# A Mamba-style mixer with two MoE stages on one core: first pair's last convolution tile moved from DVE to POOL, and ACT and DVE reordered in the second pair

## The chip, the cores and the metric

One core of a Trainium2 chip runs the whole kernel in one launch. The metric is the device time in microseconds (us). PE is the matmul engine, DVE, ACT and POOL are the three elementwise engines, SP issues the DMAs. Each engine takes its instructions strictly in program order and waits on semaphores for the others.

## The reference

The kernel computes one decoder layer for x of shape 4 x 256 x 256: a state-space mixer, then an expert layer chosen by token id, then a top-2 mixture of 16 experts, each followed by a residual and a layer norm. Only the mixer matters here.

```python
proj = x @ Win.T                       # x_ssm, z, Bm, Cm, dt_raw
dt = softplus(dt_raw + dt_bias)
xc = silu(causal_conv(x_ssm, conv_w_x))      # 4 taps along time
Bc = silu(causal_conv(Bm, conv_w_b))
Cc = silu(causal_conv(Cm, conv_w_c))
decay = exp(-dt * exp(A_log))
h = decay_t * h + dtx_t * B_t ;  y_t = h . C_t     # scan over 256 steps
y = y * rsqrt(mean(y*y) + 1e-6) * silu(z);  return y @ Wout.T
```

The causal convolution adds, for shifts s = 1, 2, 3, the projection delayed by s times one weight per channel to the projection times the weight of shift 0.

## The kernel before

The 32 heads are worked as 16 pairs. A pair has six tiles of 128 channels by 1024 tokens: tile 0 is x_ssm, tiles 1 to 4 are B and C of the two heads, tile 5 is z. The step for pair n projects pair n and carries pair n-1 through its attention-like part. Steps 0 and 1 (the first and second pair) are written out; a loop runs the other fourteen.

PE's step is twelve pieces j = 0 to 11 (`project(j)`, L881): tile j//2, half j%2, six matmuls of 512 columns each (fp32 split in a high and a low part). Between pieces it takes work on the pair before: `x_to_tokens(0)` after piece 1 and `x_to_tokens(1)` after piece 3 (four transposes, L855), scores 0 and 1 after piece 4, score 2 after piece 6, scores 3 and 4 after piece 7, 5 and 6 after piece 9 (`score(k)`, two matmuls at L895 and two at L896 in PE's records), then `mix` (L911).

ACT copies each finished half out of PSUM with the weight of shift 0 (`copy(j)`, L1389, into `conv`). DVE adds the three other taps of a tile in place, reading the undelayed projection from PSUM (`tap`, L1748: `scalar_tensor_tensor`; a tile of 1024 tokens is four instructions, tile 0 six of half the width). ACT then applies SiLU to the tile (`silu`, L1374) and to z (`z`, L1380). A PSUM bank is free for PE when copy and taps have read it (`half_read`).

For the pair before, POOL writes the logarithms of the decays, batch by batch (`log_decay`, two subtractions at L527 and a mask at L533; for the first pair it first waits for `cum_b`, which comes back through DRAM). ACT takes their exponent (`exp_decay(b)`, L1395), after a table load (L1448). DVE scales the transposed x by dt (`x_scaled`, L1723, into `xs`), and multiplies the scores by the decays (`weigh(k)`, L1732). POOL also splits the next pair's weights (`split`, L515 and L517).

What orders the work is each engine's program. For ACT and DVE it is a table by place: `work[j]` is what ACT does after `copy(j)`, `between[m, i]` what DVE does ahead of tap i of tile m. The waits that matter: score 0 needs `x_scaled(0)` and the SiLU of tiles 0 to 2 of its pair; odd scores need all five SiLUs; score k >= 2 needs `weigh(k-2)`, since two PSUM banks alternate; the taps of tile m need both its copies.

In step 0 POOL turns dt into the decay exponents (L584 and L586), and DVE sums them (`sum_dt`, L1682) and takes dt and the sums by token (`take_dt`, L1690 and L1693).

## Time and profile before

| what | us |
|---|---|
| median of 3 runs (659.62, 659.84, 665.16) | 659.84 |
| the profiled execution's own time | 660.5 |
| its span, first to last instruction | 658.8 |
| PE busy | 626.3 (95%) |
| DVE busy | 534.4 (81%) |
| POOL busy | 476.3 (72%) |
| ACT busy | 453.3 (69%) |

The profiled execution took 660.5 us, 1.7 us more than its span. Busy shares are means over stages with different limits; step 1 of the mixer, where the change lies, is roughly 27 to 56 us of the span.

### The profile page before, as it was taken

Reading aid. Unit: us, or ns where it says so; the run is one execution under the profiler, and the core shown is the slowest. Engines: PE = TensorE matmul, PEld = TensorE weight load, DVE = VectorE, ACT = ScalarE, POOL = GpSimd, SP = SyncE. Lnnn points to the kernel's source line nnn. Section 1 sums busy time; section 2 is a strip of 40 time slices with the busy share of each in tenths; the row PEclk is TensorE's granted clock in tenths of the full one; section 3 lists DMA queues with packets and bytes.
Section 4 is the critical chain, followed back from the end, with each engine's and each line's share of the span. In section 5 each row is a group of like instructions: output and inputs, shape, how many; then the busy total and the mean of one; then the engine's idle time right before and its main releaser. Section 6 shows DMA issues by size and latency. Waiting matters only on the chain.

```text
span 658.8 us, 12050 instructions
## 1 busy us (share of the span) xinstructions
PE 626.3 (95%) x3545; PEld 491.5 (75%) x3545; DVE 534.4 (81%) x858; ACT 453.3 (69%) x742; POOL 476.3 (72%) x456
## 2 busy tenths in 40 slices
PE   7989999999999999999999999999999999989981
PEld 6677888878888888788887888877888877545540
DVE  6999999999999999999999999966972648822245
ACT  3768788797887978878888788786522455423346
POOL 4396989879888798788987989587742564855454
PEclk9999999999999999999999999999999999989995
DMA  4261113111131121211312113032044296359645
GB/s 162 85 260 50 65 50 112 64 48 64 48 112 64 48 72 48 104 64 48 106 43 75 64 48 111 0 129 102 17 110 118 73 252 267 105 148 258 184 115 155
DMA packets 25993, 66.66 MB, mean 101 GB/s; under 512 B 4099, under 2 KB 16899, under 8 KB 23179
## 3 DMA queue, kind: packets, MB, share of 16 engines
q1 hardware_dynamic: 23131, 58.54, 26.5%
q0 software_dynamic: 2832, 7.75, 4.5%
q8 instruction: 15, 0.25, 0.2%
q14 instruction: 15, 0.12, 0.1%
HBM read 58.00 MB, written 9.85 MB: 103 GB/s over the span
## 4 chain that ended last, share of the span: by engine, by line
PE 80%; DVE 8%; POOL 4%; issue 3%; DMA 2%; ACT 1%; another core or an unknown queue 0%; POOLq 0%; ACTq 0%; DVEq 0%
PE ps L881 37%; PE ps L895 9%; PE ps L911 7%; PE ps L896 4%; DVE conv L1748 4%; PE ps L1175 4%; PE ps L813 3%; PE ps L831 3%; PE ps L855 2%; PE ps L1224 2%; POOL conv L754 2%; PE ps L920 1%; PE ps L921 1%; POOL conv L670 1%; PE ps L1048 1%
## 5 line engine op out<-in xcount | busy, mean ns | idle before, releaser
L1748 DVE SCALAR_TENSOR_TENSOR conv<-ps,w_raw,conv 128x506 f32<-128x506 f32 (+3 forms) x352 | 320.5, 933 | 14.7 <-ACT conv L1389 8.4
L881 PE MATMUL ps<-x_hi,w_hi 128*128 128x512 f32 x384 | 158.1, 412 | 3.3 <-DVE x_lo L1669 2.2
L1389 ACT ACTIVATE conv<-ps,w_raw 128x512 f32<-128x512 f32 x160 | 108.2, 687 | 64.0 <-PE ps L881 63.5
L881 PE MATMUL ps<-x_hi,w_lo 128*128 128x512 f32 x384 | 151.3, 394 | 0.0
L881 PE MATMUL ps<-x_lo,w_hi 128*128 128x512 f32 x384 | 150.0, 391 | 0.0
L527 POOL TENSOR_TENSOR decay<-cum_b,cum_tok 128x512 f32<-128x512 f32 (+1 forms) x128 | 103.3, 828 | 9.1 <-DMA cum_b<-cum_scratch 9.1
L881 PEld LDWEIGHTS ps<-x_hi,w_hi 128*128 128x128 f32 x384 | 72.3, 188 | 21.1 <-issue 2.4
L533 POOL TENSOR_TENSOR decay<-decay,mask 128x512 f32<-128x512 f32 x64 | 82.6, 1291 | 5.0
L881 PEld LDWEIGHTS ps<-x_hi,w_lo 128*128 128x128 f32 x384 | 72.0, 188 | 16.8 <-DVE w_lo L1674 0.2
L881 PEld LDWEIGHTS ps<-x_lo,w_hi 128*128 128x128 f32 x384 | 72.4, 189 | 12.7
L1374 ACT ACTIVATE conv<-conv 128x1024 f32<-128x1024 f32 x80 | 79.3, 1059 | 1.5 <-DVE conv L1748 1.5
L895 PE MATMUL ps<-conv 128*128 128x256 f32 x256 | 78.2, 387 | 1.9 <-DVE xs L1723 1.7
L1732 DVE TENSOR_TENSOR decay<-ps,decay 128x384 f32<-128x384 f32 x128 | 67.9, 550 | 9.6 <-PE ps L896 7.7
L542 POOL TENSOR_TENSOR y_all<-z_gate,y_all 128x512 f32 (+1 forms) x32 | 41.9, 1310 | 40.3 <-ACT y_all L1408 40.3
L547 POOL TENSOR_TENSOR y_lo<-y_sq,y_hi 128x512 fp32r<-128x512 f32 x32 | 41.2, 1288 | 27.8 <-ACT y_sq L1401 27.8
L1395 ACT ACTIVATE decay<-decay 128x768 f32<-128x768 f32 x64 | 52.2, 838 | 4.4 <-POOL decay L533 4.4
L896 PEld LDWEIGHTS ps<-conv 128*128 128x128 f32 x256 | 48.6, 190 | 6.6
L517 POOL TENSOR_TENSOR w_lo<-w_raw,w_hi 128x1536 fp32r<-128x1536 f32 x15 | 52.2, 3481 | 1.2
L895 PEld LDWEIGHTS ps<-conv 128*128 128x128 f32 x256 | 43.3, 190 | 10.6 <-issue 5.5
L896 PE MATMUL ps<-conv 128*128 128x128 f32 x256 | 49.2, 274 | 0.0
L911 PE MATMUL ps<-decay,xs 128*64 128x256 f32 (+1 forms) x512 | 48.9, 332 | 0.0
L911 PEld LDWEIGHTS ps<-decay,xs 128*64 128x64 f32 x512 | 31.7, 136 | 14.4 <-issue 3.2
(287 smaller groups left out, 1097.6 us busy)
## 6 DMA issues: line engine op xcount, KB each, us to landing
cum_b<-cum_scratch SPq DMA_DIRECT2D x16, 1024.0 KB, 4.6
w_raw<-in_winT SPq DMA_DIRECT2D x15, 778.0 KB, 4.4
y_all<-in_wgu SPq DMA_DIRECT2D x4, 1408.0 KB, 11.8
late<-in_wdn SPq DMA_DIRECT2D x2, 1408.0 KB
x_scratch<-conv SPq DMA_DIRECT2D x19, 128.0 KB, 4.9
late<-in_woutT SPq DMA_DIRECT2D x1, 2048.0 KB, 8.3
ys_scratch<-y_blk SPq DMA_DIRECT2D x32, 64.0 KB
res_scratch<-conv SPq DMA_DIRECT2D x11, 130.0 KB
```

The costliest lines, as they stand in the source:

```text
L517: pool.tensor_tensor(w_lo[:, par, :], raw, w_hi[:, par, :].bitcast(F32), ALU.subtract).then_inc(S["w_split"], 1)
L527: pool.tensor_tensor(decay[:, 2 * b:2 * b + 2, c:t], cum_b[:, qp, :, b * T + j * P:(b + 1) * T], cum_tok[:, 2 * b + j, bass.ds(q * 2, 2)]. ...
L533: pool.tensor_tensor(diag, diag, mask[:, :].unsqueeze(1).unsqueeze(1).broadcast_to([P, 2, 2, P]), ALU.add).then_inc(S["p_arg"], 1)
L881: mm = pe.matmul(ps[:, tile_bank(n, tile) + hf, :], wp[:, par, w], xp[:, kk, t], start=(i == 0), stop=(i == 5))
L895: pe.matmul(ps[:, 4 + k % 2, 0:T], Bm[:, c0:c0 + P], Cm[:, c0:c0 + T], start=True, stop=True)
L896: pe.matmul(ps[:, 4 + k % 2, T:SC], Bm[:, c1:c1 + P], Cm[:, c1:c1 + P], start=True, stop=True).then_inc(S["s_done"], 1)
L911: mm = pe.matmul(ps[ch, 6 + g, (b % 2) * T + j * P:(b % 2) * T + T], xs[:, 2 * b + j, ch], decay[:, 2 * b + h, c:t], start=(j == 0), stop= ...
L1374: act.activation(conv[:, pp, tile, :], conv[:, pp, tile, :], ACT.Silu).then_inc(S["a_silu"], 1)
L1389: act.activation(conv[:, par, tile, hf * 512:(hf + 1) * 512], ps[:, tile_bank(n, tile) + hf, :], ACT.Copy, scale=w_raw[:, par, tap:tap + 1 ...
L1395: act.activation(d, d, ACT.Exp).then_inc(S["a_decay"], 1)
L1732: dve.tensor_tensor(decay[:, k, :], ps[:, 4 + k % 2, 0:SC], decay[:, k, :], ALU.mult).then_inc(S["v_m"], 1)
L1748: dve.scalar_tensor_tensor(out=o[:, :, s:], in0=u[:, :, 0:T - s], scalar=w_raw[:, par, c:c + 1], in1=o[:, :, s:], op0=ALU.mult, op1=ALU.ad ...
```

## The change

For the first pair alone, the taps of tile 4 leave DVE. ACT copies both halves of that tile out of PSUM a second time, unscaled (`raw`), into a free row of `y_all`. POOL does the three taps of each half as a multiplication into scratch and an addition into `conv`: twelve instructions, each waiting for the one before. They stand on POOL behind the dt work and ahead of the first `log_decay`. PE's banks are freed by `raw`. SP waits for the POOL taps before it starts its loop of loads (that loop overwrites the first pair's weights).

In step 1 ACT does only SiLU 0 and 1 of the first pair at the end of step 0; SiLU 2 and 3 come after copy 1, and SiLU 4, z(1) and the table load after copy 3. DVE does both `x_scaled` behind the taps of tile 0, ahead of tile 1. Some semaphores are merged without a change of order.

```diff
+            sp.wait_ge(S["p_tap"], 4 * (TAPS - 1))
             with sp.Fori(0, (NPAIR - 2) // 2) as k:
...
+            def first_taps():
...
+                m = NCONV - 1
+                o = conv[:, 0, m, :].rearrange("p (b t) -> p b t", b=NB)
+                u = last_raw.rearrange("p (b t) -> p b t", b=NB)
+                for h in range(2):
+                    pool.wait_ge(S["a_copy"], 2 * m + h + 1)
+                    pool.wait_ge(S["a_raw"], h + 1)
+                    b = slice(2 * h, 2 * h + 2)
+                    for s in range(1, TAPS):
...
+                        pool.tensor_scalar(part, u[:, b, 0:T - s], w_raw[:, 0, c:c + 1], None, ALU.mult).then_inc(S["p_tap"], 1)
+                        pool.wait_ge(S["p_tap"], done + 1)
+                        pool.tensor_tensor(o[:, b, s:], o[:, b, s:], part, ALU.add).then_inc(S["p_tap"], 1)
+                        pool.wait_ge(S["p_tap"], done + 2)
...
+            first_taps()
             pool.wait_ge(S["st_cum"], 32)
...
                 def silu(p, pp, tile):
-                    ge(act, S["v_tap"], p * TAP_N + TAP_AT[tile + 1])
+                    if isinstance(p, int) and p == 0 and tile == NCONV - 1:
+                        act.wait_ge(S["p_tap"], 4 * (TAPS - 1))
+                    else:
+                        ge(act, S["v_tap"], p * TAP_N + TAP_AT[tile + 1])
...
-                if mid:
+                if isinstance(n, int) and n == 1:
+                    work[0] += [lambda: z(0)]
+                    work[1] += [lambda: silu(q, qp, 2), lambda: silu(q, qp, 3)]
+                    work[3] += [lambda: silu(q, qp, 4), lambda: z(1)]
+                elif mid:
                     work[0] += [lambda: z(0), lambda: silu(q, qp, 4)]
                     work[1] += [lambda: z(1)]
...
+                    work[8] += [lambda: raw(8)]
+                    work[9] += [lambda: raw(9)]
...
-                    work[1] += [lambda: act.preload_act_table_set("natural_log_exp_and_others")]
+                    work[3 if isinstance(n, int) and n == 1 else 1] += [
+                        lambda: act.preload_act_table_set("natural_log_exp_and_others")]
...
-                    for tile in range(4):
+                    for tile in range(2 if isinstance(n, int) and n == 0 else 4):
...
-                if mid:
+                if isinstance(n, int) and n == 1:
+                    between[1, 0] = [lambda: x_scaled(0), lambda: x_scaled(1)]
+                elif mid:
                     between[0, 5] = [lambda: x_scaled(0)]
```

On ACT, from the end of step 0 (the last three copies of step 0) to the copies around the exponents of step 1, before. L1389 are copies, L1374 SiLUs, L1380 z, L1395 exponents:

```order
L1389 ACTIVATE conv<-ps,w_raw 128x512 [waits u_done] x3
L1453 ACT_TABLE_LOAD
L1374 ACTIVATE conv<-conv 128x1024 [waits v_tap] x4
L1389 ACTIVATE conv<-ps,w_raw 128x512 [waits u_done]
L1380 ACTIVATE z_gate<-ps 128x512 [waits u_done]
L1374 ACTIVATE conv<-conv 128x1024 [waits v_tap]
L1389 ACTIVATE conv<-ps,w_raw 128x512 [waits u_done]
L1380 ACTIVATE z_gate<-ps 128x512 [waits u_done]
L1448 ACT_TABLE_LOAD
L1389 ACTIVATE conv<-ps,w_raw 128x512 [waits u_done] x3
L1395 ACTIVATE decay<-decay 128x768 [waits p_arg] x2
L1389 ACTIVATE conv<-ps,w_raw 128x512 [waits u_done] x2
```

The SiLU of tile 4 stands after copy 0 of step 1 and waits for DVE's taps; copies 2, 3 and 4 follow the table load. The same place now (copies are L1415, SiLUs L1400, z L1406, exponents L1426), from the first raw copy on:

```order
L1420 ACTIVATE y_all<-ps 128x512
L1491 ACT_TABLE_LOAD
L1400 ACTIVATE conv<-conv 128x1024 [waits v_tap] x2
L1415 ACTIVATE conv<-ps,w_raw 128x512 [waits u_done]
L1400 ACTIVATE conv<-conv 128x1024 [waits v_tap] x2
L1415 ACTIVATE conv<-ps,w_raw 128x512 [waits u_done] x2
L1400 ACTIVATE conv<-conv 128x1024 [waits p_tap]
L1406 ACTIVATE z_gate<-ps 128x512 [waits u_done]
L1486 ACT_TABLE_LOAD
L1415 ACTIVATE conv<-ps,w_raw 128x512 [waits u_done]
L1426 ACTIVATE decay<-decay 128x768 [waits p_arg] x2
L1415 ACTIVATE conv<-ps,w_raw 128x512 [waits u_done] x2
```

The SiLU of tile 4 now waits for POOL, and copy 4, both exponents and copy 5 stand behind it.

On POOL, at the same place, before: the two dt instructions, then the first `log_decay`:

```order
L584 TENSOR_TENSOR y_all<-y_all 64x512 [waits a_dt]
L586 TENSOR_SCALAR y_all<-y_all,head_c 64x512 [waits d_dt]
L527 TENSOR_TENSOR decay<-cum_b,cum_tok 128x2x256 [waits ld_cum0,d_dtT,st_cum]
L527 TENSOR_TENSOR decay<-cum_b,cum_tok 128x2x128
L533 TENSOR_TENSOR decay<-decay,mask 128x2x2x128 [waits p_arg]
```

And now (L606 and L608 are the dt instructions, L531 the first subtraction of `log_decay`):

```order
L608 TENSOR_SCALAR y_all<-y_all,head_c 64x512 [waits d_dt]
L595 TENSOR_SCALAR y_all<-y_all,w_raw 128x2x255 [waits a_raw,a_copy]
L597 TENSOR_TENSOR conv<-conv,y_all 128x2x255 [waits p_tap]
L595 TENSOR_SCALAR y_all<-y_all,w_raw 128x2x254 [waits p_tap]
L597 TENSOR_TENSOR conv<-conv,y_all 128x2x254 [waits p_tap]
...
L597 TENSOR_TENSOR conv<-conv,y_all 128x2x253 [waits p_tap]
L531 TENSOR_TENSOR decay<-cum_b,cum_tok 128x2x256 [waits d_dtT,ld_cum0,st_cum,p_tap]
```

Twelve instructions moved in between the dt work and every `log_decay` of the first pair, which also stand ahead of the split of the third pair's weights.

## Rows read from the trace of the kernel before

**Rows 1.** The page, its part on the chain that ended last, by engine.

```profile
PE 80%; DVE 8%; POOL 4%; issue 3%; DMA 2%; ACT 1%; another core or an unknown queue 0%; POOLq 0%; ACTq 0%; DVEq 0%
```

**Rows 2.** Busy us by stretch: PE, PEld, DVE, ACT, POOL; then clock, DMA.

```profile
35.00:40.00 5.00, 3.29 (x18) 2.40 (x16) 4.96 (x8) 4.52 (x6) 4.84 (x6) 1.00 1.00 407
...
57.00:90.00 33.00, 33.00 (x181) 26.73 (x179) 31.28 (x43) 28.23 (x40) 26.66 (x22) 1.00 0.23 81
```

**Rows 3.** Timeline, PE, step 1: start, duration, instructions, idle before and releaser.

```profile
30.54 0.60 PE L855 MATMUL ps<-ident,conv 128*128 128x128 f32 x4
...
32.23 0.50 PE L881 MATMUL ps<-x_hi,w_hi 128*128 128x512 f32 x1 [1.09 <-DVE conv L1748]
...
37.22 0.67 PE L895 MATMUL ps<-conv 128*128 128x256 f32 x2 [0.16 <-DVE xs L1723]
...
39.66 0.67 PE L895 MATMUL ps<-conv 128*128 128x256 f32 x2 [1.55 <-DVE xs L1723]
...
46.17 0.67 PE L895 MATMUL ps<-conv 128*128 128x256 f32 x2 [0.17 <-DVE decay L1732]
```

**Rows 4.** Timeline, DVE, steps 0 and 1.

```profile
28.80 7.68 DVE L1748 SCALAR_TENSOR_TENSOR conv<-ps,w_raw,conv 128x1020 f32<-128x1020 f32 x9
36.40 0.68 DVE L1723 TENSOR_TENSOR xs<-ps,dt_tok 128x512 f32<-128x512 f32 x1
...
42.97 2.58 DVE L1748 SCALAR_TENSOR_TENSOR conv<-ps,w_raw,conv 128x1020 f32<-128x1020 f32 x2
45.47 0.55 DVE L1732 TENSOR_TENSOR decay<-ps,decay 128x384 f32<-128x384 f32 x1
```

**Rows 5.** Groups by shape, DVE, 20 to 60 us: count, busy us, mean ns.

```profile
L1748 DVE SCALAR_TENSOR_TENSOR conv<-ps,w_raw,conv 128x506 f32<-128x506 f32 x17 | 12.1, 739 | 0.2
...
L1748 DVE SCALAR_TENSOR_TENSOR conv<-ps,w_raw,conv 128x1020 f32<-128x1020 f32 x7 | 8.9, 1273 | 0.0
```

**Rows 6.** The chain of work in order of time: start, us, work; one piece j.

```profile
58.03 1.38 PE ps L881 x6
```

**Rows 7.** Timeline, ACT, end of step 0 and step 1.

```profile
23.05 0.69 ACT L1389 ACTIVATE conv<-ps,w_raw 128x512 f32<-128x512 f32 x1 [0.30 <-PE ps L881]
24.41 0.69 ACT L1389 ACTIVATE conv<-ps,w_raw 128x512 f32<-128x512 f32 x1 [0.67 <-PE ps L881]
...
26.41 3.90 ACT L1374 ACTIVATE conv<-conv 128x1024 f32<-128x1024 f32 x4
...
35.00 1.28 ACT L1448 ACT_TABLE_LOAD   x1
...
39.33 0.85 ACT L1395 ACTIVATE decay<-decay 128x768 f32<-128x768 f32 x1 [0.47 <-POOL decay L533]
41.98 0.69 ACT L1389 ACTIVATE conv<-ps,w_raw 128x512 f32<-128x512 f32 x1 [1.81 <-PE ps L881]
```

**Rows 8.** Timeline, POOL, steps 0 and 1.

```profile
22.25 1.29 POOL L584 TENSOR_TENSOR y_all<-y_all 64x512 f32<-64x512 f32 x1 [2.66 <-ACT y_all L1360]
23.64 0.69 POOL L586 TENSOR_SCALAR y_all<-y_all,head_c 64x512 f32<-64x512 f32 x1
33.40 1.61 POOL L527 TENSOR_TENSOR decay<-cum_b,cum_tok 128x512 f32<-128x512 f32 x2 [9.06 <-DMA cum_b<-cum_scratch]
35.09 1.29 POOL L533 TENSOR_TENSOR decay<-decay,mask 128x512 f32<-128x512 f32 x1
36.33 1.62 POOL L527 TENSOR_TENSOR decay<-cum_b,cum_tok 128x512 f32<-128x512 f32 x2
...
47.97 3.50 POOL L517 TENSOR_TENSOR w_lo<-w_raw,w_hi 128x1536 fp32r<-128x1536 f32 x1
```

**Rows 9.** Groups by shape, POOL: a normalisation late in the kernel, two pointer scalars.

```profile
L670 POOL TENSOR_SCALAR conv<-conv,cum_b 128x256 f32<-128x256 f32 x6 | 7.3, 1225 | 0.2
```

**Rows 10.** Timeline, PE, among the last matmuls.

```profile
642.21 0.43 PE L1224 MATMUL ps<-late,h_T 88*64 x1 [1.86 <-ACT h_T L1560]
```

**Rows 11.** Busy time by stretch there; columns as in rows 2.

```profile
643.00:644.00 1.00, 1.00 (x10) 0.65 (x8) 0.48 (x1) 0.99 (x2) 0.70 (x2) 0.64 0.19 42
```

More of the change, by code:

```diff
@@ L159, in build_layer @@
         xT_raw = y_all[:, 0:2, :]
+        last_raw, last_tap = y_all[:, 8, :], y_all[:, 9, :]
         wdt = y_all[:, 2, 0:KD * H].rearrange("p (k h) -> p k h", k=KD)
@@ L267, in build_layer @@
         ln_r = xs[:, 0:4, :].rearrange("p (r a) d -> p r (a d)", r=2)
-        names = ("ld_x ld_x1 ld_c ld_first f_hi f_lo z_const st_cum d_x d_dt a_dt s_dt s_dtT d_dtT "
+        names = ("ld_x ld_x1 ld_c ld_first f_hi z_const st_cum d_x d_dt a_dt s_dt d_dtT "
                  "w_split u_done p_arg p_lo s_done xt_done y_done ms_done "
                  "a_copy a_z a_silu a_decay a_sq a_ln a_rs "
-                 "v_tap v_xs v_m v_yz v_y "
+                 "v_tap a_raw p_tap v_xs v_m v_yz v_y "
                  "ld_wo ld_xt ld_ctx ld_id ld_rt o0 r0 s0 q0 n0 s2 q2 n2 a_link "
@@ L309, in half_read @@
             m, h = f // 2, f % 2
+            if isinstance(n, int) and n == 0 and m == NCONV - 1:
+                return S["a_raw"], h + 1
             return S["v_tap"], n * TAP_N + TAP_AT[m] + 1 + [
@@ L576, in step @@
                     log_decay(n, par, 1)
+            def first_taps():
[7 more added lines that the diff above has]
+                    for s in range(1, TAPS):
+                        c = m * TAPS + TAPS - 1 - s
+                        done = 2 * (h * (TAPS - 1) + s - 1)
+                        part = last_tap[:, (s % 2) * HALF:(s % 2 + 1) * HALF].rearrange("p (b t) -> p b t", b=2)[:, :, s:]
+                        pool.tensor_scalar(part, u[:, b, 0:T - s], w_raw[:, 0, c:c + 1], None, ALU.mult).then_inc(S["p_tap"], 1)
+                        pool.wait_ge(S["p_tap"], done + 1)
+                        pool.tensor_tensor(o[:, b, s:], o[:, b, s:], part, ALU.add).then_inc(S["p_tap"], 1)
+                        pool.wait_ge(S["p_tap"], done + 2)
             pool.wait_ge(S["w_split"], 1)
@@ L791, in turn_dt @@
                                           ident[0:2 * H, 0:2 * H])
-                mm.then_inc(S["s_dtT"], 1)
+                mm.then_inc(S["s_dt"], 1)
             def project_early(b, first, end):
@@ L871, in project @@
                     if isinstance(n, int) and n == 0 and j == 1:
-                        pe.wait_ge(S["d_x"], 4)
+                        pe.wait_ge(S["d_x"], 5)
                     if isinstance(n, int) and n == 0 and j == 4:
@@ L879, in project @@
                             if isinstance(n, int) and n == 0 and j == 0 and i == 2:
-                                pe.wait_ge(S["f_lo"], 1)
+                                pe.wait_ge(S["d_x"], 3)
                             mm = pe.matmul(ps[:, tile_bank(n, tile) + hf, :], wp[:, par, w], xp[:, kk, t],
@@ L1390, in copy, with raw @@
                                    scale=w_raw[:, par, tap:tap + 1]).then_inc(S["a_copy"], 1)
+                def raw(j):
+                    hf = j % 2
+                    act.activation(last_raw[:, hf * 512:(hf + 1) * 512], ps[:, tile_bank(0, j // 2) + hf, :], ACT.Copy
+                                   ).then_inc(S["a_raw"], 1)
                 def exp_decay(b):
@@ L1667, in split_x @@
                 dve.tensor_copy(x_hi[:, :, t], xT_raw[:, :, t]).then_inc(S["d_x"], 1)
-                dve.wait_ge(S["d_x"], 2 * f + 1)
+                dve.wait_ge(S["d_x"], 3 * f + 1)
                 dve.tensor_tensor(x_lo[:, :, t], xT_raw[:, :, t], x_hi[:, :, t].bitcast(F32), ALU.subtract
@@ L1674, in _ @@
             dve.tensor_tensor(w_lo[:, 0, 0:WA], w_raw[:, 0, W0:W0 + WA], w_hi[:, 0, 0:WA].bitcast(F32), ALU.subtract
-                              ).then_inc(S["f_lo"], 1)
+                              ).then_inc(S["d_x"], 1)
             split_x(1)
@@ L1686, in take_dt @@
             def take_dt():
-                dve.wait_ge(S["s_dtT"], 1)
+                dve.wait_ge(S["s_dt"], 2)
                 for f in range(2):
@@ L1733, in weigh @@
                                       ).then_inc(S["v_m"], 1)
+                own = NCONV - 1 if isinstance(n, int) and n == 0 else NCONV
                 def tap(m, i):
                     halves, s = TAPS_OF[m][i]
+                    got = 1 + TAP_N - TAP_AT[own] if (m, i) == (own - 1, len(TAPS_OF[own - 1]) - 1) else 1
                     if s == 1:
@@ L1749, in tap @@
                                              scalar=w_raw[:, par, c:c + 1], in1=o[:, :, s:],
-                                             op0=ALU.mult, op1=ALU.add).then_inc(S["v_tap"], 1)
+                                             op0=ALU.mult, op1=ALU.add).then_inc(S["v_tap"], got)
                 def gate(p, pp, g):
@@ L1783, in step @@
                     between[4, 0] = [take_dt]
-                if mid:
+                if mid and (1, 0) not in between:
                     between.setdefault((1, 1), []).append(lambda: x_scaled(1))
@@ L1794, in step @@
                             f()
-                        tap(m, i)
+                        if m < own:
+                            tap(m, i)
                 if mid:
```

## The prediction, made before the changed kernel ran

> **What bounds the kernel now.** I read the chain of waits first: PE holds 80% of it [rows 1]. The busy time by stretch shows why: in the loop (57 to 90) PE is busy 33.00 us of 33.00 while DVE has 1.7 us to spare [rows 2], so PE carries any delay at the start of the loop to the end, and the change is worth what it does to PE in step 1. There PE stands three times [rows 3]: 1.09 us before piece 2 (until 32.23), because DVE still adds the taps of the first pair's tile 4; 1.55 us before score 1 (until 39.66), because `x_scaled(1)` stands late in DVE's program; 0.17 us before score 4 (46.17). The ceiling of any gain here is these 2.8 us, 0.4% of the kernel. About 1% is what a measurement of this kernel can tell from no change.
>
> **DVE's part.** Four taps go: two of 1.27 and two of 0.74 us [rows 5], 4.0 us. They are the first four of the nine instructions that begin at 28.80 [rows 4], so pair two's taps could start there; they wait for ACT's copy 0.
>
> **ACT's part.** raw(8) fits the 0.67 us in which ACT waited between copies 8 and 9 (23.74 to 24.41) [rows 7]. raw(9) costs 0.6, but two SiLUs leave (3.90/4 = 0.98 each [rows 7]), so ACT is free about 29.0. Piece 0 ends a piece of 1.38 [rows 6] ahead of the transposes at 30.54 [rows 3], so copy 0 runs at about 29.35 to 30.05. DVE then does six half taps at 0.73 to 34.45 and both `x_scaled` (0.68 each, 0.60 apart [rows 4]) to 35.7.
>
> **PE up to score 0.** `raw` frees the bank at 24.4, so piece 2 follows the first transposes at 31.0 and not at 32.23. Pieces 2, 3 and 4 with the second transposes end at 35.6; score 0 (`x_scaled(0)` ready at 35.1) starts there and not at 37.22. PE is 1.6 us ahead.
>
> **POOL's part, the large term.** POOL stood 9.06 us between the dt work and the first `log_decay` (24.33 to 33.40, waiting for `cum_b`) [rows 8]. Into this gap go twelve dependent instructions. The addition of two 128x510 inputs is like the 1.29 us at L584 or L533; the multiplication by one pointer scalar is nearest to L586, 64x512 in 0.69; a dependent POOL instruction starts 0.08 to 0.10 after the one before ends (23.54 to 23.64, 35.01 to 35.09) [rows 8]. A tap of a half is 1.28 + 0.69 + 2 x 0.085 = 2.14, six are 12.85. Begun at 24.4 (raw(8) done) they end at 37.25: 3.85 past the point at which the first `log_decay` started. The gap hides 9 us of the 12.85; the rest pushes all that POOL does behind it.
>
> Who waits for that: (1) the SiLU of tile 4 (37.3 to 38.35), and with it score 1: PE starts it at about 38.45, where it was 39.66, so 1.2 us ahead, after standing some 2 us. (2) ACT's queue: behind that SiLU stand z(1) (taken as a copy, 0.69, of which 0.1 overlaps its neighbour), the table load (1.28 [rows 7]) and copy 4 (0.6): 40.8. (3) `log_decay` for batches 0 and 1: 2.93 apart (33.40 to 36.33 [rows 8]), the second one's mask done 2.93 + 1.61 + 0.08 + 1.29 = 5.9 after the start, so at 43.25 where it was 39.3. `exp_decay(1)` waited for exactly that at 39.33 [rows 7]; it now runs at 43.27, takes 0.85 (0.75 to the next start [rows 7], as neighbours overlap by 0.1) and has copy 5 queued behind it: 44.02 to 44.71. Before, copy 5 ran at 41.98 [rows 7], released by PE. (4) DVE's taps of tile 2 need copy 5: they start at 44.75, where they started at 42.97 [rows 4]. They are two instructions, 2.50 to the next start, so `weigh(2)` moves from 45.47 to 47.25. (5) Score 4 needs `weigh(2)`: from 46.17 to 47.95.
>
> PE itself would be there sooner: from score 1 to score 4 it has 46.17 - 39.66 - 0.17 = 6.3 us of work, so from 38.45 it is ready at about 45.1 (with 0.4 of waiting for `weigh(0)`, which needs the late first exponent) and stands 2.7 us. The lead of 1.2 turns into a delay of **1.78 us**.
>
> **What the delay meets later.** DVE is nearly always busy there (4.96 of 5 us in 35 to 40, 31.28 of 33 in the loop [rows 2]), so it shifts by the same 1.8 and can't win it back for PE. POOL's split of pair three ended at 51.47 [rows 8], shifts by 3.9 to 55.4 and is needed for piece 0 of step 2. Piece 1 of that step starts at 58.03 [rows 6], so piece 0 with two small matmuls behind it at about 56.1, and 57.9 with the delay: hidden, with 2.5 to spare; if POOL were later still by more than that, PE would wait there as well. SP's load for pair three, so far released by the last tap of tile 4 (28.80 + 3.95, about 32.8), waits for POOL's 37.3; the split that needs it comes four `log_decay` later (4 x 2.93, at 49). The next `cum_b` load stands behind it in SP's queue, but waits for the last `log_decay` as it did. Both stay hidden. The semaphores that are merged keep their order: nothing.
>
> **Sum.** 660.5 + 1.8 = 662.3 for an execution like the profiled one. Its span of 658.8 is 1.7 less, and the change lies inside it. It stood 0.7 above the median of the runs, 659.84, so the median I forecast is 659.84 + 1.8 = **661.6**.
>
> **The open price.** Only the POOL taps lack rows of their own. From above: L670, a POOL `TENSOR_SCALAR` with two pointer scalars, took 1.225 us for 128x256 [rows 9], 2.45 at double width; with it six multiplications cost 14.7 instead of 4.1. From below: DVE does a half tap in 0.74, both operations in one [rows 5], which bounds six at 4.4. I take L586: a multiplication with one pointer scalar at the same width, in the same place of the program.
>
> The row bears a rule in part: POOL's addition of 512 columns takes 1.29 [rows 8] where DVE takes about 0.74 for multiplication and addition together [rows 5]. The Trainium skill, "GPSIMD Engine Reference", section 4.1 on engine selection, advises VectorE for elementwise work and calls GpSimd about two times slower for operations with two inputs. By that factor on the whole tile the sum would be 2 x 4.0 = 8.0 us of POOL work; by the rows it is 12.85, since one DVE instruction becomes two on POOL. The factor alone would put this change in rival B.
>
> **Rival A, slower: the clock.** PE's stands of about 2 us (36.2 to 38.4) and 2.7 us (45.1 to 47.9) are longer than any in the mixer now. Near the end PE stood 1.86 us until 642.21 [rows 10], and within the next 1.8 us its granted clock fell: 0.64 as the mean of 643 to 644 [rows 11], a mix of the 2.4 and 1.2 GHz levels. Around the stand of 1.55 [rows 3] the clock stays 1.00 (35 to 40 [rows 2]). A fall after the first stand is mostly hidden in the second. A fall after the second one makes pieces of 1.38 take 2.8; one to three of them cost 1.4 to 4.1 us more: 663.0 to 665.7. The Trainium skill, "TensorE: Matmul & The Clock Gate", part 1, says that the throttled clock is the default and that activity releases it; the fall in rows 11 agrees, and the time it gives here is the one just worked out.
>
> **Rival B, faster: POOL is quick enough.** If the taps end by about 33.4 (9 us in all, 1.5 a tap), `log_decay` starts as before; the SiLU of tile 4 follows copy 3, score 1 follows score 0, and `weigh(2)` is bound by DVE's own work, near 43.4: score 4 at 43.95, 2.2 us sooner, 657.6. Between 9 and 11 us of taps the result lies between this and no change. For it: the low bound; that POOL is idle there. Against it: the additions at L584 and L533, both 1.29 [rows 8], six of which alone are 7.7 before any multiplication.
>
> **Rival C, slower by over 1%: the multiplication is dear.** At L670's price the taps take 23.4 us, 10.6 longer, and the chain from `log_decay` to score 4 passes it on whole: 661.6 + 10.6 = 672.2. It decides against the kernel by more than 1% from a multiplication of about 1.5 us on. Against it: L586 has the same first operation, and what sets L670 apart is the second pointer.
>
> **Rival D: the change does not do what it says.** It does: the POOL rows stand in the program. What could fail is that DVE's loss of 4.0 us shows nowhere; as worked out, that is the forecast.
>
> **How the numbers follow.** Forecast (660.5 to 662.7, half a microsecond to one either way for the gaps between POOL instructions) 0.58; A 0.20; B and what lies between it and no change 0.14; C 0.08. Leaving out C and the lower half of B, the range is 659.0 to 665.7. Faster by over 1% would be under 653.2, beyond the ceiling: 0.01. Slower by over 1% is above 666.4: nearly all of C, 0.07. The rest, 0.92, is within 1%.
>
> **What would show it.** Right: twelve POOL instructions from 24.4 to about 37; piece 2 at 31.0 with no stand before it; a stand of 2 us before score 1 released by ACT's SiLU; a longer one before score 4, DVE having waited for copy 5 and ACT for `log_decay`; PE 1.8 us late when the loop starts. Wrong: a multiplication far from 0.69, a clock under 1.00 near 48, or an early `exp_decay(1)`.

## The result and the profile of the changed kernel

In 25 runs of each on the same chips the kernel before took 661.58 us (median, 658.97 to 668.19) and the changed one 668.03 us (666.07 to 674.15). The ratio is 1.0099, interval [1.0074, 1.0124]: slower by 6.5 us, where +1.8 was forecast, and above the range (659.0 to 665.7). Of the 6.4 us between the forecast median and the measured one, 1.7 are the kernel before itself, whose median was 659.84 in the three runs known ahead and 661.58 here; 4.7 are the change.

The first profile of the changed kernel fell into a disturbed execution (677.90 us), so the rows here are those of a second profile of the same kernel, 668.30 us with a span of 666.6.

The chain of waits by engine, which answers to [rows 1], gives DVE less (3%, before 8%) and PE, POOL and ACT more:

```profile
PE 83%; POOL 6%; ACT 4%; DVE 3%; issue 2%; DMA 1%; another core or an unknown queue 1%; SPq 0%; ACTq 0%; POOLq 0%; DVEq 0%
```

POOL's timeline, the same place as [rows 8] (start, duration, instructions, idle before and its releaser):

```profile
22.23 1.29 POOL L606 TENSOR_TENSOR y_all<-y_all 64x512 f32<-64x512 f32 x1 [2.70 <-ACT y_all L1383]
23.63 0.69 POOL L608 TENSOR_SCALAR y_all<-y_all,head_c 64x512 f32<-64x512 f32 x1
24.38 1.59 POOL L595 TENSOR_SCALAR y_all<-y_all,w_raw 128x510 f32<-128x510 f32 x1
26.05 1.56 POOL L597 TENSOR_TENSOR conv<-conv,y_all 128x510 f32<-128x510 f32 x1
...
39.79 1.56 POOL L595 TENSOR_SCALAR y_all<-y_all,w_raw 128x506 f32<-128x506 f32 x1
41.44 1.25 POOL L597 TENSOR_TENSOR conv<-conv,y_all 128x506 f32<-128x506 f32 x1
42.77 1.61 POOL L531 TENSOR_TENSOR decay<-cum_b,cum_tok 128x512 f32<-128x512 f32 x2
```

Every one of the six multiplications takes 1.56 to 1.59 us; the price in the forecast was 0.69, the duration of the dt multiplication just above them (L608, again 0.69). The additions cost what was expected (1.25 to 1.29; the first 1.56). The twelve end at 42.69, not at 37.25, and the first `log_decay` starts at 42.77, where it started at 33.40 [rows 8].

ACT's timeline, against [rows 7]:

```profile
42.72 1.06 ACT L1400 ACTIVATE conv<-conv 128x1024 f32<-128x1024 f32 x1 [8.12 <-POOL conv L597]
...
48.69 0.85 ACT L1426 ACTIVATE decay<-decay 128x768 f32<-128x768 f32 x1 [1.70 <-POOL decay L537]
49.44 1.25 ACT L1415 ACTIVATE conv<-ps,w_raw 128x512 f32<-128x512 f32 x2
```

ACT stands 8.12 us for POOL's taps and then 1.70 for the mask of batch 1. Copy 5, which PE released at 41.98 before, follows at 49.44. DVE's timeline, against [rows 4]:

```profile
25.27 1.26 DVE L1720 TENSOR_TENSOR_SCAN y_all<-one,y_all 64x256 f32<-64x256 f32 x2
...
47.02 1.02 DVE L1770 TENSOR_TENSOR decay<-ps,decay 128x384 f32<-128x384 f32 x2 [7.25 <-ACT decay L1426]
50.14 2.59 DVE L1789 SCALAR_TENSOR_TENSOR conv<-ps,w_raw,conv 128x1020 f32<-128x1020 f32 x2 [2.10 <-ACT conv L1415]
52.65 0.55 DVE L1770 TENSOR_TENSOR decay<-ps,decay 128x384 f32<-128x384 f32 x1
```

DVE, which had no idle time here before, stands 7.25 us for the first exponent and 2.10 for copy 5; its `weigh(2)` moves from 45.47 to 52.65. PE's timeline, against [rows 3]:

```profile
30.52 0.60 PE L878 MATMUL ps<-ident,conv 128*128 128x128 f32 x4
...
35.53 0.59 PE L918 MATMUL ps<-conv 128*128 128x256 f32 x2
...
43.83 1.22 PE L918 MATMUL ps<-conv 128*128 128x256 f32 x2 [7.48 <-ACT conv L1400]
...
53.34 0.67 PE L918 MATMUL ps<-conv 128*128 128x256 f32 x2 [1.07 <-DVE decay L1770]
...
66.73 0.60 PE L878 MATMUL ps<-ident,conv 128*128 128x128 f32 x4
```

The stands before piece 2 and before score 0 are gone, as forecast. Score 1 stands 7.48 us for ACT's SiLU, and score 4 comes at 53.34, where it came at 46.17. The transposes of step 2 (the last row) came at 59.25 before: 7.5 us later. Busy time by stretch (columns as in [rows 2]):

```profile
35.00:40.00 5.00, 1.34 (x7) 0.95 (x6) 4.70 (x6) 0.00 (x0) 4.64 (x5) 1.00 0.76 320
40.00:45.00 5.00, 1.17 (x3) 0.99 (x4) 0.00 (x0) 2.26 (x3) 4.76 (x5) 0.64 0.15 39
...
57.00:90.00 33.00, 32.98 (x186) 26.45 (x186) 31.63 (x42) 27.30 (x38) 26.93 (x21) 1.00 0.21 78
```

From 35 to 40 PE was busy 3.29 us [rows 2]; now it is 1.34, and 1.17 in the next five. The granted clock (last column but two) fell in the long stand: it is 0.64 as the mean of 40 to 45 and 0.50 in each us from 44 to 48, so PE worked at the 1.2 GHz level from 43.83 to about 48. From 57 on PE has no idle time again, as before.

To compare kernels I count from POOL's dt addition (L584 before, L606 here), because it lies ahead of every edit; where it stands in the span differs by up to 0.8 us between executions. The three distances are: dt addition to the first transposes of step 1, from there to score 4, from there to the transposes of step 2.

```
kernel                                   to transp. to score 4  to step 2   sum   change  as ratio  measured ratio
before                                      8.29      15.63      13.08     37.00    -        -      -
changed (second profile)                    8.29      22.82      13.39     44.50   +7.50   1.0114   1.0099 [1.0074, 1.0124]
e0  changed, run again                        the profile above                                     1.0149 [1.0101, 1.0197]
e2  new order alone                         8.28      15.91      13.07     37.26   +0.26   1.0004   0.9984 [0.9949, 1.0020]
e3  PE kept busy before score 1             8.28      22.92      14.93     46.13   +9.13   1.0138   1.0128 [1.0070, 1.0187]
e4  two-input multiplication                9.12      18.92      13.39     41.43   +4.43   1.0067   1.0080 [1.0040, 1.0120]
e5  second operation x 1.0                  9.55      16.65      14.98     41.18   +4.18   1.0063   1.0052 [1.0018, 1.0085]
e9  e5, PE kept busy before score 4         9.52      16.61      13.35     39.48   +2.48   1.0038   1.0043 [1.0009, 1.0076]
e6  products by ACT, additions on POOL      9.22      14.01      13.41     36.64   -0.36   0.9995   0.9997 [0.9967, 1.0027]
e11 e6, POOL after DVE's scans              8.28      14.94      13.39     36.61   -0.39   0.9994   0.9998 [0.9964, 1.0033]
e8  one half on POOL, one on DVE            9.55      14.47      13.08     37.10   +0.10   1.0002   0.9986 [0.9954, 1.0018]
e10 e8, POOL after DVE's scans              8.28      14.25      13.07     35.60   -1.40   0.9979   1.0009 [0.9973, 1.0045]
```

"As ratio" is 1 + change / 660.5. It lies inside the measured interval in every row, so the times show no gain or loss outside this one step. The two traces agree: behind the transposes of step 2 the kernel before took 599.6 us to its end and the changed one 599.9.

### The profile page after: what moved, and what is told of

The parts are those of the page before. It is cut to its first block, busy times and chain, and to the rows that moved or that the text cites. A ratio compares the mean times of both kernels' runs of the same rounds, so it can differ in the third digit from the quotient of the medians.

```text
span 676.2 us, 12064 instructions
## 1 busy us (share of the span) xinstructions
PE 631.4 (93%) x3545; PEld 496.2 (73%) x3545; DVE 530.9 (79%) x854; ACT 454.4 (67%) x744; POOL 493.2 (73%) x468
## 4 chain that ended last, share of the span: by engine, by line
PE 82%; POOL 6%; ACT 3%; DVE 3%; issue 2%; another core or an unknown queue 2%; DMA 1%; ACTq 0%; POOLq 0%; DVEq 0%
PE ps L904 37%; PE ps L918 8%; PE ps L934 7%; PE ps L1198 4%; PE ps L919 4%; PE ps L836 3%; PE ps L854 3%; PE ps L1247 3%; PE ps L878 2%; POOL y_all L595 1%; POOL conv L597 1%; PE ps L1243 1%; PE ps L943 1%; PE ps L944 1%
## 5 line engine op out<-in xcount | busy, mean ns | idle before, releaser
L1789 DVE SCALAR_TENSOR_TENSOR conv<-ps,w_raw,conv 128x506 f32<-128x506 f32 (+3 forms) x348 | 316.7, 933 | 17.9 <-ACT conv L1415 11.7
L1415 ACT ACTIVATE conv<-ps,w_raw 128x512 f32<-128x512 f32 x160 | 108.4, 687 | 60.0 <-PE ps L904 59.4
L531 POOL TENSOR_TENSOR decay<-cum_b,cum_tok 128x512 f32<-128x512 f32 (+1 forms) x128 | 103.2, 828 | 0.1
L1400 ACT ACTIVATE conv<-conv 128x1024 f32<-128x1024 f32 x80 | 79.4, 1060 | 8.1 <-POOL conv L597 8.1
L1426 ACT ACTIVATE decay<-decay 128x768 f32<-128x768 f32 x64 | 52.3, 839 | 7.8 <-POOL decay L537 7.8
```

The costliest lines, as they stand in the source:

```text
L531: pool.tensor_tensor(decay[:, 2 * b:2 * b + 2, c:t], cum_b[:, qp, :, b * T + j * P:(b + 1) * T], cum_tok[:, 2 * b + j, bass.ds(q * 2, 2)]. ...
L1400: act.activation(conv[:, pp, tile, :], conv[:, pp, tile, :], ACT.Silu).then_inc(S["a_silu"], 1)
L1415: act.activation(conv[:, par, tile, hf * 512:(hf + 1) * 512], ps[:, tile_bank(n, tile) + hf, :], ACT.Copy, scale=w_raw[:, par, tap:tap + 1 ...
L1426: act.activation(d, d, ACT.Exp).then_inc(S["a_decay"], 1)
L1789: dve.scalar_tensor_tensor(out=o[:, :, s:], in0=u[:, :, 0:T - s], scalar=w_raw[:, par, c:c + 1], in1=o[:, :, s:], op0=ALU.mult, op1=ALU.ad ...
```

## The experiments

Three theories stood against each other. First: the multiplication is dear, and the chain that the prediction described passes its price on whole. Second: the fall of PE's clock in the stand of 7.5 us makes the loss. Third: the new order on ACT and DVE makes it, whoever does the taps.

**e1_price: what one instruction costs.** The kernel before, with scratch instructions behind POOL's last one.

```diff
+                link(pool.tensor_scalar(o[0:64], a[0:64], sc[0:64], -1.0, ALU.mult, ALU.mult))
...
+                link(pool.tensor_scalar(o, a, sc, None, ALU.mult))
+                link(pool.tensor_scalar(o, a, 2.0, None, ALU.mult))
+                link(pool.tensor_scalar(o, a, sc, sd, ALU.mult, ALU.mult))
...
+                link(pool.tensor_tensor(o, a, m, ALU.add))
+                link(pool.tensor_tensor(o, a, sc.broadcast_to([P, 512]), ALU.mult))
```

> Kernel before, with twenty POOL instructions added at the very end of POOL's program (ten forms, each twice, each waiting for the one before), all results computed as before. Theory 1 (price): the multiplication as the changed kernel writes it (128x2x255, one pointer scalar, no second operation) takes about 1.57 us also here, with nothing else to disturb it. If the missing second operation makes it dear, the same with a second factor of -1.0 takes about 0.7; if the 128 partitions do, 64x512 without a second operation takes 0.7 as well; if the shifted two-row form does, the contiguous 128x512 takes 0.7. The rival (contention with DVE and ACT in step 1): all one-scalar forms take about 0.7 here. A multiplication by a scalar spread along the row, as a two-input instruction, takes about 1.04.

Groups by shape on POOL (count, busy us, mean ns of one, idle before):

```profile
L776 POOL TENSOR_SCALAR pr<-pr,head_pr 64x512 f32<-64x512 f32 x2 | 3.2, 1583 | 0.2
L782 POOL TENSOR_SCALAR pr<-pr,head_pr 128x510 f32<-128x510 f32 x2 | 3.1, 1572 | 0.2
...
L783 POOL TENSOR_TENSOR pr<-pr 128x512 f32<-128x512 f32 x2 | 2.5, 1260 | 0.2
L784 POOL TENSOR_TENSOR pr<-pr,head_pr 128x512 f32<-128x512 f32 x2 | 2.1, 1038 | 0.2
...
L779 POOL TENSOR_SCALAR pr<-pr,head_pr 128x512 f32<-128x512 f32 x2 | 1.5, 762 | 0.2
L781 POOL TENSOR_SCALAR pr<-pr,head_pr 128x510 f32<-128x510 f32 x2 | 1.4, 696 | 0.2
...
L774 POOL TENSOR_SCALAR pr<-pr,head_pr 64x512 f32<-64x512 f32 x2 | 1.4, 684 | 0.2
```

L774 and L781 multiply by a pointer and then by -1.0: 0.68 and 0.70 us (the same on 128x512, L775, took 0.69 and once 1.02). L776 and L782 are the same with no second operation: 1.58 and 1.57. L779, with a second pointer, takes 0.76. So neither 64 against 128 rows, nor the shifted shape, nor work beside it (PE does nothing here, DVE and ACT little) makes the price, but the missing second operation; multiplying by a constant alone takes 1.49, by a weight that is spread as a second input (L784) 1.04.

**e12_forms: whether every pair of operations is quick.** The same with other forms.

```diff
...
+                link(pool.tensor_scalar(o, a, sc, 0.0, ALU.mult, ALU.add))
+                link(pool.tensor_scalar(o, a, sc, 1.0, ALU.add, ALU.mult))
+                link(pool.tensor_scalar(o, a, sc, 1.0, ALU.subtract, ALU.mult))
+                link(pool.tensor_scalar(o, a, sc, sd, ALU.subtract, ALU.mult))
+                link(pool.tensor_scalar(o[:, 0:256], a[:, 0:256], sc, sd, ALU.subtract, ALU.mult))
+                link(pool.tensor_scalar(o[:, 0:256], a[:, 0:256], sc, sd, ALU.mult, ALU.mult))
...
```

> The kernel before, and behind POOL's last instruction eleven forms of the scalar instruction on 128 rows, twice each, on scratch; the time of the kernel is not the question. Open so far: whether the quick price (0.69 for two multiplications at 512 columns, 0.76 with two pointers) belongs to every form with two operations, and why the normalisation in rows 9 (subtraction and multiplication, two pointers) takes 1.225 at 256 columns, where the second pointer was seen to add 0.07. If the price hangs on there being a second operation, all forms with two cost 0.7 to 0.8 at 512 columns, subtraction and addition too, those with one 1.5 to 1.6, and the 1.225 comes from what stands around it late in the kernel. If two multiplications are the special case, the forms with an addition or a subtraction cost 1.5 or more: at rows 9's rate 2.4 for subtraction and multiplication at 512 columns and 1.2 at 256. A single multiplication at 256 columns then costs about 0.8, half of 1.57.

The groups of the fourth, fifth, first and sixth form in the diff (the second has the mean 696 ns, the third 2008):

```profile
L779 POOL TENSOR_SCALAR pr<-pr,head_pr 128x512 f32<-128x512 f32 x2 | 4.1, 2070 | 0.2
...
L780 POOL TENSOR_SCALAR pr<-pr,head_pr 128x256 f32<-128x256 f32 x2 | 2.4, 1216 | 0.2
...
L776 POOL TENSOR_SCALAR pr<-pr,head_pr 128x512 f32<-128x512 f32 x2 | 1.5, 771 | 0.2
...
L781 POOL TENSOR_SCALAR pr<-pr,head_pr 128x256 f32<-128x256 f32 x2 | 1.1, 558 | 0.2
```

Neither of the two expectations holds whole. Pairs of multiplications and additions are quick (0.70 to 0.77), a pair with a subtraction is not (2.01 and 2.07). The normalisation of [rows 9], 1.225 at 256 columns, is met by the subtraction with two pointers (1.216), while two pointers with two multiplications cost 0.56 there: its price came from the subtraction, not from the second pointer. A single multiplication at 256 columns took 0.93, not 0.8.

**e2_order: the new order alone.** Tile 4 goes back to DVE; ACT's and DVE's new order in the second pair stays.

```diff
-            first_taps()
...
-                    work[8] += [lambda: raw(8)]
-                    work[9] += [lambda: raw(9)]
...
-                own = NCONV - 1 if isinstance(n, int) and n == 0 else NCONV
+                own = NCONV
```

> Only the new order: tile 4 of the first pair is again tapped by DVE, no second copy on ACT, no POOL taps; ACT's and DVE's order in step 1 is the changed one. Theory 1 (the POOL taps are the whole loss): within 2 us of the kernel before, score 4 near 46, no stand of PE above 2 us, clock 1.00 from 35 to 60. Theory 3 (the new order itself costs, since SiLU 4 heads ACT's queue): 4 us or more slower than before, ratio above 1.006.

```profile
38.38 0.67 PE L914 MATMUL ps<-conv 128*128 128x256 f32 x2 [0.93 <-DVE xs L1752]
```

On PE's timeline the stands of [rows 3] have moved, not gone: 1.10 before piece 2, 0.93 before score 0, none any more before score 1, a new one of 0.85 before a later piece (42.17, released by DVE's taps) and 0.28 before score 4. The step costs 0.3 us more, and the ratio is 0.9984 with 1 inside its interval. The third theory falls.

**e3_warm: the clock held up in the long stand.** 32 dummy matmuls into a bank that nobody reads, between scores 0 and 1.

```diff
+                    if isinstance(q, int) and q == 0 and k == 1:
+                        pe.wait_ge(S["a_z"], 1)
+                        for _ in range(WARM):
+                            pe.matmul(ps[:, 6, :], w_hi[:, par, 0:P], x_hi[:, 0, 0:512], start=True, stop=True)
```

> Changed kernel, with 32 matmuls of 512 columns on PE between scores 0 and 1 of step 1, into a PSUM bank that is free there; they fill the stand of 7.5 us (32 x 0.228 = 7.3 us) and should hold the clock at 1.00. Theory 2 (the fall of the clock costs): 2.5 to 3 us faster than the changed kernel, ratio to the kernel before about 1.006. Theory 1 (score 4 is bound by the chain over POOL, ACT and DVE, the clock costs nothing): unchanged against the changed kernel, ratio about 1.010 to 1.011; PE stands again before score 4, 2 to 3 us.

PE's timeline (score 4, transposes of step 2), and then busy time and clock by stretch:

```profile
53.73 1.19 PE L923 MATMUL ps<-conv 128*128 128x256 f32 x2 [2.69 <-DVE decay L1775]
68.66 0.60 PE L879 MATMUL ps<-ident,conv 128*128 128x128 f32 x4
```

```profile
45.00:50.00 5.00, 4.76 (x24) 3.70 (x23) 1.02 (x2) 3.30 (x5) 4.92 (x6) 1.00 0.34 136
50.00:55.00 5.00, 2.31 (x10) 1.88 (x9) 4.44 (x6) 2.60 (x5) 4.84 (x7) 0.85 0.01 3
55.00:60.00 5.00, 5.00 (x22) 4.16 (x21) 3.19 (x4) 2.47 (x4) 4.92 (x2) 0.81 0.53 210
```

The clock stays at 1.00 to 50, and score 4 comes no sooner (31.20 behind the dt addition, 31.11 without the dummies): PE only waits longer for `weigh(2)`, 2.69 instead of 1.07. So the fall in the changed kernel is hidden, and the second theory falls. But now a stand of 2.69 lies where PE is the bound behind it: the clock falls after it (0.50 from 54 to 56), and score 4 to the next transposes takes 14.93 instead of 13.39.

**e4_bcast and e5_two: the multiplication made cheaper.** The rest of the change stays.

```diff
# e4_bcast
+                        pool.tensor_tensor(part, u[:, b, 0:T - s], w_raw[:, 0, c:c + 1].unsqueeze(2).broadcast_to([P, 2, T - s]),
+                                           ALU.mult).then_inc(S["p_tap"], 1)
# e5_two
+                        pool.tensor_scalar(part, u[:, b, 0:T - s], w_raw[:, 0, c:c + 1], 1.0, ALU.mult, ALU.mult).then_inc(S["p_tap"], 1)
```

> Changed kernel, with POOL's six multiplications written as two-input instructions with the weight spread along the row, nearest to L527's 1.04 us for 512 columns. Theory 1: six times 1.57 - 1.04 = 3.2 us less on POOL, passed on whole: POOL done at 39.8, score 4 at 50.4 and not at 53.6, ratio to the kernel before about 1.005 to 1.006. Theory 2 (clock): a stand of over 4 us is left, the clock falls as well, ratio within 0.002 of 1.010.

> Changed kernel with one edit: POOL's six multiplications carry a second factor, 1.0, in place of no second operation (0.70 us in the probe against 1.57). Theory 1 (price): 6 x 0.87 = 5.2 us less on POOL, the taps end near 37.8, score 4 starts near 48.4 and not at 53.6, and the loss shrinks from 7.4 to 2.2 us; ratio 1.003, or 1.006 if PE's clock falls after the stand before score 4, which in the kernel with the filled stand cost 1.7 us. Theory 2 (the long stand before score 1 and its clock are the loss): that stand shrinks from 7.5 to about 2 us, and nothing else should matter: ratio 1.000 or below.

In e4 the multiplications take 1.03 to 1.30, POOL's taps 25.06 to 40.33, and score 4 comes 25.92 behind the first tap (28.96 in the changed kernel): PE stood 3.58 before score 1 and 0.53 before score 4. Its ratio of 1.0080 is above the expected 1.005 to 1.006, which left out DVE's scans: they took 2.30 us where they had taken 1.25, and the first transposes came 0.83 later. In e5, POOL's timeline, then DVE's scans (ns: minimum, median, maximum; first and last start), then PE's:

```profile
25.14 0.70 POOL L595 TENSOR_SCALAR y_all<-y_all,w_raw 128x510 f32<-128x510 f32 x1
25.92 1.29 POOL L597 TENSOR_TENSOR conv<-conv,y_all 128x510 f32<-128x510 f32 x1
27.30 0.94 POOL L595 TENSOR_SCALAR y_all<-y_all,w_raw 128x508 f32<-128x508 f32 x1
28.33 1.52 POOL L597 TENSOR_TENSOR conv<-conv,y_all 128x508 f32<-128x508 f32 x1
...
37.25 1.26 POOL L597 TENSOR_TENSOR conv<-conv,y_all 128x506 f32<-128x506 f32 x1
```

```profile
L1720 DVE TENSOR_TENSOR_SCAN y_all<-one,y_all x2: 1102/1407/1712, 26.0 to 27.7; 64x256 f32<-64x256 f32 x2
```

```profile
28.83 0.71 PE L813 MATMUL ps<-ident,y_all 64*128 64x64 f32 x8 [1.00 <-DVE y_all L1720]
...
49.20 0.97 PE L918 MATMUL ps<-conv 128*128 128x256 f32 x2 [2.70 <-DVE decay L1770]
...
54.30 0.59 PE L918 MATMUL ps<-conv 128*128 128x256 f32 x2
```

With the second factor the multiplication costs what the prediction had assumed: 0.70 us (once 0.94), taps done 13.4 us after they began (forecast 12.85), score 4 24.06 behind the first tap (forecast 47.95 - 24.4 = 23.55). From the changed kernel to e5 POOL's taps shrink from 18.3 to 13.4 us, by 4.9, and score 4 comes 4.9 sooner: the chain passes POOL's time on one to one. That settles the first theory. Even so the kernel is 4.18 us slower than before, where 1.78 was forecast: 1.0 from score 4 itself, 1.9 behind score 4, and 1.26 ahead of everything, at DVE's scans.

**e9_fill: the 1.9 us behind score 4.** e5 with ten dummy matmuls in front of score 4.

```diff
+                    if isinstance(q, int) and q == 0 and k == 4:
...
+                        for _ in range(WARM):
+                            pe.matmul(ps[:, 6, :], w_hi[:, par, 0:P], x_hi[:, 0, 0:512], start=True, stop=True)
```

> The version with the second factor 1.0, and in front of score 4 ten dummy matmuls of 0.235 us each (2.35 us, into a bank that nobody reads) in the stand of 2.70 us. Score 4 itself stays bound by `weigh(2)`, about 16.7 us behind the first transposes of step 1 (16.65 without the dummies), with a stand of 0.3 to 0.5. If the 1.9 us that score 4 to the transposes of step 2 took longer there (14.98 against 13.08) is the clock, it stays at 1.00 from 45 to 60 us, that distance is 13.1, and the step ends 1.0 to 1.1 us later than in the kernel before, counted from transposes to transposes (29.75 against 28.71): ratio about 1.002. If something else stretched that part (the work behind POOL's late split, DVE), the distance stays near 15.0 and the ratio near 1.005.

PE's timeline in e9, scores 4 and 5:

```profile
48.36 0.67 PE L923 MATMUL ps<-conv 128*128 128x256 f32 x2 [0.41 <-DVE decay L1775]
...
51.86 0.59 PE L923 MATMUL ps<-conv 128*128 128x256 f32 x2
```

The stretch 50 to 55 in e5, then the same stretch of e9:

```profile
50.00:55.00 5.00, 5.00 (x20) 4.16 (x19) 3.65 (x5) 2.04 (x3) 4.92 (x3) 0.72 0.55 210
```

```profile
50.00:55.00 5.00, 5.00 (x34) 3.96 (x33) 4.61 (x7) 3.23 (x5) 4.92 (x2) 1.00 0.56 215
```

The granted clock is 1.00 instead of 0.72. From score 4 to score 5, with the same two pieces between them, PE takes 3.50 us and not the 5.10 of e5, and to the transposes 13.35, not 14.98: the fall cost 1.6 of the 1.9. The remaining 0.3 stands in every kernel in which DVE adds no tap of tile 4, at the usual clock as well. There DVE stands 0.37 to 0.40 us ahead of a `weigh`, where it does not in the kernel before, and the first weight load of step 2 waits for a DVE tap behind it:

```profile
58.17 0.56 DVE L1770 TENSOR_TENSOR decay<-ps,decay 128x384 f32<-128x384 f32 x1 [0.37 <-issue]
```

That row is the changed kernel's; e4, e6, e9 and e11 have the same one. The profile names no releaser for DVE's stand, so its cause stays open. The times alone (1.0043 against 1.0052) would not have told the two kernels apart, and the expected ratio of 1.002 left out the scans.

**e6_actmul and e8_half: less work for POOL.** In e6 ACT writes three weighted copies per half and POOL only adds; in e8 POOL does half 0 with the quick form and DVE half 1.

```diff
# e6_actmul
+                    for s in range(1, TAPS):
...
+                        act.activation(last_prod[:, s - 1, hf * 512:(hf + 1) * 512], ps[:, tile_bank(0, j // 2) + hf, :],
+                                       ACT.Copy, scale=w_raw[:, 0, tap:tap + 1]).then_inc(S["a_raw"], 1)
# e8_half
-                for h in range(2):
+                for h in range(1):
...
-                    work[9] += [lambda: raw(9)]
```

> Changed kernel, but ACT writes the three weighted copies of each half (scale = the weight) and POOL only adds: six additions of 1.28 us, ACT four copies of 0.59 more. Theory 1: POOL is done near 34, the first log_decay starts within 1 us of its old time, exp_decay(1) near 41; ACT's SiLUs and copy 0 of pair two come 2.4 us later, so DVE's taps start near 32; score 4 at 46 to 47, ratio 0.999 to 1.002. Theory 2: also no long stand, the same ratio; what tells is whether the first log_decay and score 4 move together.

> Tile 4 of the first pair divided: POOL taps half 0 only (three two-operation multiplications and three additions, about 6.5 us, done near 31, inside its gap), DVE taps half 1 (2.2 us), the changed order kept. Theory 1: the first log_decay starts at its old time, about 33.5, score 1 near 37, score 4 near 44.8, 1.4 us sooner than in the kernel before; ratio 0.997 to 1.000. Theory 3 (the new order costs): score 4 later than 46.2.

In both the taps end before the DMA releases `log_decay`, and score 4 comes 1.2 to 1.6 us nearer to the transposes than before. The step still ends where it did: the transposes themselves come 0.9 and 1.3 later, behind the scans, as in e5.

**e10_half_late and e11_act_late: POOL kept off until the scans are done.** One wait more in e8 and in e6.

```diff
+            pool.wait_ge(S["d_dt"], 3)
             first_taps()
```

> The version with half 0 of the tile on POOL and half 1 on DVE, and POOL's taps begun only when DVE's two scans are done. Counted from POOL's dt addition, which lies ahead of every edit: in the kernel before, the first transposes of step 1 come 8.29 us behind it and those of step 2 37.00; without the new wait they came 9.55 and 37.10 behind it, with the two scans at 2.74 us where the kernel before has 1.25. If POOL's reads hold the scans up, they are back at 1.25 to 1.30, the first transposes come 8.3 behind the dt addition, the six POOL instructions (1.5 us later, 6.4 long) still end before the first `log_decay` is released by its DMA (11.15 behind the dt addition), score 4 stays 14.5 behind the transposes, and the step ends at 35.8: 1.2 us ahead of the kernel before, ratio 0.998, which the interval of the times will hardly tell from 1. If something else stretches the scans, they stay at 2.7 and the step ends at 37.1 or later.

> The version with the three products by ACT and only the six additions on POOL, which begin only when DVE's two scans are done. Without the new wait: scans 2.43 us, first transposes 9.22 behind POOL's dt addition, first `log_decay` 12.55, transposes of step 2 36.64 behind it. If POOL's reads hold the scans up: scans 1.25 to 1.30, first transposes 8.3; the six additions (7.8 us, begun about 4.3 behind the dt addition) end at 12.1, so `log_decay` is 1 us later than in the kernel before and released by the additions, no more by its DMA; score 4 comes 14.0 to 14.5 behind the transposes and the step ends at 35.7 to 36.2, 0.8 to 1.3 ahead of the kernel before, ratio 0.998 to 0.999. If something else stretches the scans, the step ends at 36.6 or, with the additions 1.5 us later, at up to 38.

e10, timelines of POOL, DVE and PE:

```profile
27.39 0.69 POOL L595 TENSOR_SCALAR y_all<-y_all,w_raw 128x510 f32<-128x510 f32 x1 [2.32 <-DVE y_all L1721]
...
34.25 1.61 POOL L531 TENSOR_TENSOR decay<-cum_b,cum_tok 128x512 f32<-128x512 f32 x2 [0.47 <-DMA cum_b<-cum_scratch]
```

```profile
26.04 1.25 DVE L1721 TENSOR_TENSOR_SCAN y_all<-one,y_all 64x256 f32<-64x256 f32 x2
```

```profile
31.28 0.60 PE L879 MATMUL ps<-ident,conv 128*128 128x128 f32 x4
...
58.60 0.60 PE L879 MATMUL ps<-ident,conv 128*128 128x128 f32 x4
```

The scans are back at 1.25, the transposes 8.28 behind the dt addition, and POOL still ends 0.47 us before the DMA. The step is 1.40 us shorter than in the kernel before, the only gain of size that any version shows in its trace; the times (1.0009, 1 well inside the interval) neither confirm nor deny 0.2%. In e11 the scans are back as well, but DVE's first tap of the pair waits for ACT's copy 0 in either version, 9.5 us behind the dt addition, so the earlier transposes gain nothing: 36.61, 0.4 over the expectation.

**e0_after: the changed kernel again**, without an edit, beside e5, e6 and e8.

> The changed kernel again, on the same chip as the three others, for its ratio beside theirs and a second profile. All theories: ratio 1.010, POOL's multiplications 1.57 us, score 4 near 53.6, PE's clock near 0.5 from 40 to 50.

1.0149, above the first measurement but with an overlapping interval; its profile is the one read in the section on the result.

## Why the prediction was wrong, step by step

- **DVE's and ACT's parts, PE up to score 0: right.** Piece 2 followed the first transposes without a stand, the second transposes came at 33.71 and score 0 at 35.53 (forecast 35.6).
- **POOL's part: the step that failed.** The term "the multiplication by one pointer scalar is nearest to L586, 64x512 in 0.69" measured 1.57. L586 has a second operation, the multiplication by -1.0, and the new instruction has none; e1 shows that this alone takes it from 0.69 to 1.57. The gaps (0.08 to 0.10) and the additions (five of six) were right. Six times 0.87 is 5.2 us of the 5.4 by which POOL ended late.
- **Who waits for that: right in its mechanism.** SiLU 4, score 1, the mask of batch 1, `exp_decay(1)`, copy 5, the taps of tile 2, `weigh(2)`, score 4: each stands in the trace with the releaser that was named. The forecast of 1.78 with 5.4 added is 7.2; measured from the transposes to score 4 are 7.19 (22.82 - 15.63).
- **Rival C was the case, for another reason and at half its price.** It was given 0.08 because "what sets L670 apart is the second pointer". The second pointer costs 0.07 (e1); L670 is dear because of its subtraction (e12). The point from which C was to decide, 1.5 us for a multiplication, is where it lies.
- **Rival A is real, but hidden here.** In the changed kernel the clock fell in the stand before score 1 and cost nothing (e3). With the price as forecast (e5) it would have cost 1.6 us (e9), inside the 1.4 to 4.1 given for it, since the stand of 2.70 then lies in front of score 4.
- **What no step had.** With the price as forecast the first additions on POOL would have met DVE's scans: 1.26 us (e5). So even the right price would have given about 4.2 us, not 1.8.
- **What the delay meets later: right but for 0.3 us.** From 57 on PE is busy 32.98 of 33; the delay of the step arrives whole at the end. POOL's later split stayed hidden (it ended at 60.77, 2.6 us ahead of step 2's first piece at 63.37). DVE's stand of 0.37 (e9) was not foreseen.

## What to carry to other kernels

Price a moved operation by a row with the same instruction, the same operations and the same kinds of operands: a row that differs in one of them is a bound, not a price. When work is packed into an idle gap of an engine, look at what the other engines do in that gap too, and at what is queued behind it, since beyond the gap's end every further microsecond is passed on whole. And a stand of PE just ahead of work that PE bounds can cost more than its own length: here the two of 2.7 us cost 1.5 and 1.6 us more (e3, e5), while after the one of 1.55 in the kernel before the clock stayed at 1.00.
